# Byte rows for edge tiles, block counts in place of a histogram, eight load buffers in one stage of a graph network

### What is the reference?

```python
def _L1_gnn_ref(h, src, dst, theta_w, phi_w, fc1_w, bn0_g, bn0_b, bn1_g, bn1_b):
    n = h.shape[0]
    x_src = h[src]
    x_dst = h[dst]
    e = (x_dst - x_src) @ theta_w.T + x_src @ phi_w.T
    e = jax.nn.relu(_bn(e, bn0_g, bn0_b))
    e = e @ fc1_w.T
    e = jax.nn.relu(_bn(e, bn1_g, bn1_b))
    agg = jax.ops.segment_sum(e, dst, num_segments=n)
    cnt = jax.ops.segment_sum(jnp.ones((e.shape[0],), e.dtype), dst, num_segments=n)
    x = agg / jnp.maximum(cnt, 1.0)[:, None]
    return jax.nn.relu(x + h)
```

### What was edited?

1. The slot rows are also stored as bytes (`rows8`), and the edge-tile stage loads those. The comparison that makes the one-hot tiles then reads uint8 and writes bfloat16, as before.
2. A new phase counts the edges of each block only, from one-hot tiles of the high part; the histogram runs only if the edges are not sorted. The count of edges at each node comes from the output stage instead: a column of ones stands beside the 128 columns of each tile of values, so that the summing matmul has 129 columns, and ScalarE copies the extra column out once a window.
3. In the product stage the tiles loaded from `e_tiles` have a ring of eight buffers; before, they shared the ring of five with the other tiles.

```diff
+def phase_block_counts(nc, s, z, k, a, tag):
+    NB1, W = s.NB1, 16 * s.NB1
...
+        def hot(u, t0):
+            return nc.vector.tensor_tensor(hi1[u][:, :].rearrange("p (m v t) -> p m v t", m=2, t=8), iota,
+                                           a["hi"][:, bass.ds(t0, 16)].rearrange("p (m t) -> p m t", t=8).unsqueeze(2)
+                                           .broadcast_to([P, 2, NB1, 8]), ALU.is_equal).then_inc(made[u], 1)
+        def add(u):
+            for m in range(2):
+                last = nc.tensor.matmul(tot[:, :], ones_b[:, :], hi1[u][:, m * W // 2:(m + 1) * W // 2], start=False, stop=False)
+            last.then_inc(used[u], 1)
...
+                nc.vector.tensor_reduce(a["in_block"][:, :], tot[:, :].rearrange("p (b t) -> p b t", t=8), AX, ALU.add).then_inc(out, 1)
...
 def phase_histogram(nc, s, z, k, a, tag):
...
+                with if_disorder(dve, z, a):
+                    h.vector_start(dve)
...
 def phase_bucket_sort(nc, s, k, B):
...
+                    nc.gpsimd.dma_start(B.rows8[bass.ds(w, 1), :].rearrange("o (t e) -> (o t) e", e=P), rows8[:, :]).then_inc(stored, 16)
...
+                    nc.scalar.copy(rows8[:, :], rtp[0:2 * NT, :]).then_inc(rows_set, 1)
...
 def phase_edge_tiles(nc, s, k, B, PP, RP, e_tiles, stats):
...
-        buf = [sb(f"t_rows{n}", 2 * GE * (b - a), BF16) for n, (a, b) in enumerate(B.pieces)]
+        buf = [sb(f"t_rows{n}", 2 * GE * (b - a), U8) for n, (a, b) in enumerate(B.pieces)]
...
-                        load_piece(B, sp, w, m, buf[m], rows_in[m])
+                        load_piece(B, sp, w, m, buf[m], rows_in[m], B.rows8)
...
 def phase_fc_tiles(nc, s, k, B, fcT, sc, sh, e_tiles, stats, empty):
...
-    X = Ring(NQ, 4, True)
+    X, I = Ring(NQ, 4, True), Ring(NQ, 8)
...
-                        x = X.slot(q)
-                        sp.wait_ge(a_made[x], X.before(w, q) + 1)
+                        back, p = I.user_before(q)
+                        sp.wait_ge(a_made[X.slot(p)], X.before(w, p) + (1 + a0 + back * X.uses[X.slot(p)]))
...
 def phase_out_tiles(nc, s, k, B, fcs, shrow, sc, sh, e_tiles, acc, counts):
...
-                    nc.scalar.copy(acc[:, bass.ds(w * D, D)], sps[:, :]).then_inc(copied, 1)
+                    nc.scalar.copy(acc[:, bass.ds(w * D, D)], sps[:, 0:D])
+                    nc.scalar.copy(counts[:, bass.ds(w, 1)], sps[:, D:]).then_inc(copied, 1)
...
-                            last = nc.tensor.matmul(sps[:, :], oh[x][:, j * P:(j + 1) * P], zr[x][:, j * D:(j + 1) * D],
+                            last = nc.tensor.matmul(sps[:, :], oh[x][:, j * P:(j + 1) * P], zr[x][:, j * D1:(j + 1) * D1],
```

More of the change, by code:

```diff
@@ L20 @@
 U32 = mybir.dt.uint32
+U8 = mybir.dt.uint8
 ALU = mybir.AluOpType
@@ L385, in tensor_end, with _ @@
         self.nc.tensor.matmul(self.hist[:, :], zero[:, :], zero[:, 0:self.s.NB1], start=False, stop=True).then_inc(self.done, 1)
+def phase_block_counts(nc, s, z, k, a, tag):
+    NB1, W = s.NB1, 16 * s.NB1
+    with ExitStack() as ctx:
+        sb, ps, sem = scope(nc, ctx, k)
+        R = range(2)
+        hi1 = [sb(f"bc_hi{u}" + tag, W, BF16) for u in R]
+        ones_b, zero_b = sb("bc_ones" + tag, P, BF16), sb("bc_zero" + tag, W // 2, BF16)
+        tot = ps("bc_tot" + tag, W // 2)
+        made, used = [sem(f"bc_made{u}") for u in R], [sem(f"bc_used{u}") for u in R]
+        ready, done, out = sem("bc_ready"), sem("bc_done"), sem("bc_out")
+        n = z.TT // 16
+        iota = k["iota_8"][:, 0:8 * NB1].rearrange("p (v t) -> p v t", t=8).unsqueeze(1).broadcast_to([P, 2, NB1, 8])
+        def hot(u, t0):
[6 more added lines that the diff above has]
+            last.then_inc(used[u], 1)
+        with nc.Block() as block:
+            @block.vector
+            def _(dve):
+                nc.vector.tensor_copy(ones_b[:, :], k["ones"][:, :]).then_inc(ready, 1)
+                nc.vector.memset(zero_b[:, :], 0.0).then_inc(ready, 1)
+                nc.vector.memset(a["counts"][:, :], 0.0).then_inc(ready, 1)
+                for u in R:
+                    dve.sem_inc(used[u], 1)
+                with dve.Fori(0, n // 2) as i:
+                    for u in R:
+                        dve.wait_ge(used[u], i + 1)
+                        hot(u, (i * 2 + u) * 16)
+                for u in range(n % 2):
+                    dve.wait_ge(used[u], n // 2 + 1)
+                    hot(u, (n - 1) * 16)
+                dve.wait_ge(done, 1)
+                nc.vector.tensor_reduce(a["in_block"][:, :], tot[:, :].rearrange("p (b t) -> p b t", t=8), AX, ALU.add).then_inc(out, 1)
+                dve.wait_ge(out, 1)
+                dve.wait_ge(ready, 3)
+            @block.tensor
+            def _(pe):
+                pe.wait_ge(ready, 2)
+                nc.tensor.matmul(tot[:, :], zero_b[:, 0:P], zero_b[:, :], start=True, stop=False)
+                with pe.Fori(0, n // 2) as i:
+                    for u in R:
+                        pe.wait_ge(made[u], i + 1)
+                        add(u)
+                for u in range(n % 2):
+                    pe.wait_ge(made[u], n // 2 + 1)
+                    add(u)
+                nc.tensor.matmul(tot[:, :], zero_b[:, 0:P], zero_b[:, :], start=False, stop=True).then_inc(done, 1)
@@ L388, in phase_histogram, with if_disorder @@
+def if_disorder(eng, z, a):
+    return eng.If(eng.value_load(a["disorder"][0:1, 0:1], min_val=0, max_val=z.rows) > 0)
 def phase_histogram(nc, s, z, k, a, tag):
@@ L394, in _ @@
             def _(dve):
[L395 to L399, removed]
+                with if_disorder(dve, z, a):
+                    h.vector_start(dve)
+                    with dve.Fori(1, n + 1) as i:
+                        for u in range(2):
+                            h.vector_half(dve, i, u)
+                    h.vector_end(dve)
             @block.tensor
             def _(pe):
[L403 to L407, removed]
+                with if_disorder(pe, z, a):
+                    h.tensor_start()
+                    with pe.Fori(1, n + 1) as i:
+                        for u in range(2):
+                            h.tensor_half(pe, i, u)
+                    h.tensor_end()
 def phase_offsets(nc, s, z, k, a, L, tag):
@@ L442, in _ @@
             def _(pe):
-                nc.tensor.matmul(p1[:, 0:NB1], k["ones"][:, :], a["counts"][:, :], start=True, stop=True)
                 nc.tensor.matmul(p1[:, NB1:2 * NB1], k["after"][:, :], a["counts"][:, :], start=True, stop=True).then_inc(sums, 1)
@@ L457, in _ @@
                 dve.wait_ge(sums, 1)
-                c.step(nc.vector.tensor_copy(bc[:, :], p1[:, 0:NB1]))
+                c.step(nc.vector.tensor_copy(bc[:, :], a["in_block"][:, :]))
                 c.step(nc.vector.tensor_tensor_scan(inc[:, :], k["ones"][:, 0:NB1], bc[:, :], 0.0, ALU.mult, ALU.add))
@@ L785, in sort_state @@
     W = z.C * P
-    return dict(counts=L["counts"], first=sb("first", s.NB1), gblock=sb("gblock", z.NGS), block_rows=sb("block_rows", 4 * s.NB1 + 2, I32, 1),
+    return dict(counts=L["counts"], first=sb("first", s.NB1), in_block=sb("in_block", s.NB1), gblock=sb("gblock", z.NGS), block_rows=sb("block_rows", 4 * s.NB1 + 2, I32, 1),
                 rows=nc.dram_tensor("rows" + tag, [max(z.NGS * GE, W * P) + 16 * P + GE, 4], F32).ap(),
@@ L838, in __init__ @@
         self.rows, self.ends = dram("rows", [self.WM, 2 * self.NT * P], BF16), dram("ends", [self.WM * P, self.NT], BF16)
+        self.rows8 = dram("rows8", [self.WM, 2 * self.NT * P], U8)
         self.mask = dram("mask", [self.WM, self.NT * P], F32)
@@ L1479, in piece_of, with load_piece @@
     return next(n for n, (a, b) in enumerate(B.pieces) if a <= q < b)
-def load_piece(B, eng, w, n, buf, landed):
+def load_piece(B, eng, w, n, buf, landed, rows=None):
     a, b = B.pieces[n]
     end = min(b * GE, B.AT * P)
-    src = B.rows[bass.ds(w, 1), :] if not isinstance(w, int) else B.rows[w:w + 1, :]
+    rows = B.rows if rows is None else rows
+    src = rows[bass.ds(w, 1), :] if not isinstance(w, int) else rows[w:w + 1, :]
     eng.dma_start(buf[:, :].rearrange("p (f x) -> p f x", f=2)[:, :, 0:end - a * GE],
@@ L1516, in phase_bucket_sort @@
         rows, mask = sb("bs_rows", P, BF16, 2 * NT), sb("bs_mask", P, F32, NT)
+        rows8 = sb("bs_rows8", P, U8, 2 * NT)
         stp, rtp, nps = ps("bs_stp", P), ps("bs_rtp", P, BF16), ps("bs_nps", NT)
@@ L1545, in _ @@
                     pool.wait_ge(lst_set, w + 2)
-                    pool.wait_ge(rows_set, w + 1)
+                    pool.wait_ge(rows_set, w * 2 + 2)
                     pool.wait_ge(ends_set, w + 2)
@@ L1551, in _ @@
                     nc.gpsimd.dma_start(B.rows[bass.ds(w, 1), :].rearrange("o (t e) -> (o t) e", e=P), rows[:, :]).then_inc(stored, 16)
+                    nc.gpsimd.dma_start(B.rows8[bass.ds(w, 1), :].rearrange("o (t e) -> (o t) e", e=P), rows8[:, :]).then_inc(stored, 16)
                     nc.gpsimd.dma_start(B.ends[bass.ds(w * P, P), :], ends[:, :]).then_inc(stored, 16)
```

(74 more changed lines are left out.)

### What does the profiler show before the change?

How to read it: one execution, slowest core, us unless ns; L and a number is a source line. 1 busy time by engine, 2 the same in 40 slices (tenths; PEclk the granted TensorE clock), 3 DMA queues, 4 the chain that set the end, 5 groups by cost and what they waited for, 6 DMA issues and landing times. The chain is left out here.

```text
span 11174.6 us, 317325 instructions
## 1 busy us (share of the span) xinstructions
PE 8588.3 (77%) x97527; PEld 6963.3 (62%) x97675; DVE 8220.2 (74%) x17003; ACT 4504.9 (40%) x8976; POOL 1358.2 (12%) x1625
## 2 busy tenths in 40 slices
PE   6144667886888755899994888788899959949996
PEld 5132224664777644899993556433799956648886
DVE  7498777777999866666666666566788877788887
ACT  0021001112666411566663333476677746613333
POOL 0010000110000000566560000000000002200000
PEclk9855555555999855999997999899999979979998
DMA  1100000000444311333333998677455510000000
GB/s 39 13 0 11 4 4 9 11 11 25 160 162 162 123 36 33 116 125 122 123 123 119 306 311 309 226 239 237 133 145 145 145 48 5 5 3 3 3 3 13
DMA packets 617095, 1065.01 MB, mean 95 GB/s; under 512 B 132197, under 2 KB 226381, under 8 KB 617018
## 3 DMA queue, kind: packets, MB, share of 16 engines
q1 hardware_dynamic: 487514, 890.86, 25.3%
q10 hardware_dynamic: 121152, 162.43, 3.9%
q0 software_dynamic: 8352, 10.85, 0.3%
HBM read 869.33 MB, written 194.56 MB: 95 GB/s over the span
## 5 line engine op out<-in xcount | busy, mean ns | idle before, releaser
L2453 POOL TENSOR_TENSOR acc<-acc,m_sum 128x544 f32<-128x544 f32 (+1 forms) x637 | 810.4, 1272 | 1235.3 <-ACT m_sum L2420 1195.0
L2317 DVE TENSOR_TENSOR m_msg<-m_vps,m_msg 128x512 f32<-128x512 f32 (+1 forms) x637 | 427.4, 671 | 414.3 <-PE m_vps L2358 376.5
L2382 PE MATMUL m_sps<-m_msg,m_oh 128*128 128x136 f32 x4900 | 697.3, 286 | 0.0
L2572 DVE BATCH_NORM_STATS2 stats<-t_es 128x512 f32 (+1 forms) x637 | 429.2, 674 | 357.2 <-ACT t_es L2607 351.6
L2780 PE MATMUL u_sps<-u_r,u_oh 128*128 128x128 f32 x4900 | 655.9, 276 | 24.3 <-ACT u_r L2738 24.3
L1429 PE MATMUL sp_out_x<-x,sp_adj_x 128*128 128x128 f32 x4802 | 672.8, 284 | 0.0
L2585 PE MATMUL t_eps<-t_oht,p_parts 128*128 128x512 bf16 x1764 | 486.6, 381 | 237.9 <-DVE t_oht L1495 225.2
L1413 PE MATMUL sp_aps_x<-sp_ohw_x,sp_oh_x 128*128 128x128 bf16 x7350 | 537.4, 221 | 166.1 <-DVE sp_ohw_x L1380 166.0
L2022 PE MATMUL s_qps<-q_parts,s_oht 128*128 128x128 bf16 x7203 | 511.4, 220 | 199.2 <-DVE s_oht L1495 146.8
L2764 PE MATMUL u_zps<-fcs,u_a 128*128 128x128 f32 x4916 | 655.3, 276 | 6.7 <-ACT u_a L2732 6.7
L2663 PE MATMUL g_z<-g_a,fcT 128*128 128x512 f32 (+1 forms) x1274 | 596.7, 600 | 79.9 <-ACT g_a L2651 69.7
(11 more groups left out here) (587 smaller groups left out, 20571.0 us busy)
## 6 DMA issues: line engine op xcount, KB each, us to landing
u_e<-e_tiles SPq DMA_DIRECT2D x591, 256.0 KB, 2.8
e_tiles<-t_es ACTq DMA_DIRECT2D x588, 256.0 KB, 5.4
g_e<-e_tiles SPq DMA_DIRECT2D x588, 256.0 KB, 3.4
s_rows<-bucket_rows SPq DMA_DIRECT2D x148, 768.0 KB, 4.1
m_rows<-bucket_rows SPq DMA_DIRECT2D x148, 768.0 KB, 4.1
t_rows<-bucket_rows SPq DMA_DIRECT2D x148, 768.0 KB, 7.0
s_rows<-bucket_rows SPq DMA_DIRECT2D x49, 896.0 KB, 5.0
m_rows<-bucket_rows SPq DMA_DIRECT2D x49, 896.0 KB, 5.1
```

What stands on the lines that cost most here:

```text
L2382: last = nc.tensor.matmul(sps[x][:, at:at + M], oh[x][:, j * P:(j + 1) * P], msg[x][:, j * M:(j + 1) * M], start=True, stop=True)
L2453: nc.gpsimd.tensor_tensor(at, at, sums[x][:, 0:n * M], ALU.add).then_inc(added, 1)
L2572: nc.vector.bn_stats(stats[:, bass.ds(w * (NQ * 6) + q * 6, 6)], es[x][:, 0:B.held(q) * P]).then_inc(stat[x], 1)
```

### How fast was the old version?

| | before |
|---|---|
| time of the profiled execution | 11176.15 us |
| span in its profile | 11174.6 us |
| PE, DVE, ACT, POOL busy | 77%, 74%, 40%, 12% of the span |
| DMA | 1065.01 MB, mean 95 GB/s |
| edge-tile stage | about 6061 to 7100 us |
| product stage (`phase_fc_tiles`) | about 7169 to 7841 us |
| output stage (`phase_out_tiles`) | about 7890 to 9022 us |

### Faster or slower?

Change in run time: -3.8%.

The changed kernel takes 10747.72 us (median of 4 runs, 10746.49 to 10751.21), the kernel before beside it 11171.63 us: a ratio of 0.9621 with a 95% interval of 0.9604 to 0.9638. The profiled spans are 11174.6 and 10749.4 us, 425 us apart.

The account below looks back on a forecast made before the run. Stages run serially, so savings add: VectorE paced the histogram, transfers the edge tiles, load waits held the product stage, PE was busy in the output. 11173 - 145 - 125 - 95 + 22 = 10830 us, range 10760 to 10970.

Parts of the forecast that it names:

- All three gains: Savings forecast in three serial stages: histogram 145 us, edge tiles 125 us, product stage 95 us.
- the losses: Forecast costs: some 15 us in the output stage, perhaps 7 us in the sort.
- Edge tiles: Edge-tile stage: transfers bound its 1039 us at 309 GB/s; byte rows cut a quarter of traffic, saving 125 us.
- VectorE as the next limit: Edge-tile stage after: comparison about 650 ns plus statistics 694, some 1.4 us a group, 910 us with waits.
- The halving of the comparison's rate: Edge-tile stage: on bytes the comparison loses half its rate, 472 ns for 1024 elements becoming about 650 ns.
- Product stage: Eight buffers let loads run ahead, ending ScalarE's load waits (176 us); matmuls then set the pace; 95 us saved.
- the 577 us: Product stage: the pace that the matmuls set once loads run ahead, near 577 us.
- Histogram: Start of kernel: 104 tiles replace 208 pairs, 218 us becoming some 65, plus about 8 for phase and branch; 145 saved.
- The 0.57 us for a one-hot tile of 800 elements: Block counts: each of 104 new tiles takes about 0.57 us, some 65 us in all with waits.
- The forecast's 218 us: Histogram before: VectorE sets its pace with 208 pairs of one-hot tiles, 143.5 + 74.6 = 218 us.
- Output stage and sort: Extra column on half the output matmuls and a copy a window, some 15 us; sort's copy and store, perhaps 7.

### Why the prediction missed

It forecast 10830 us, 10760 to 10970; measured were 10748. All three gains were real and in the places named, and each was larger than forecast; the losses were smaller.

**Edge tiles: forecast 125 us, measured 159. This is the largest miss, and the step was wrong, not only its size.** The prediction said that before the change the transfers' rate bound the stage (309 GB/s, DMA engines 0.90 busy), and that after it VectorE would, with a comparison of about 650 ns and statistics of 694 and some waits, 910 us. Neither holds. What set the pace before was the ring of result buffers: each holds its tile until its store to DRAM has landed, and ScalarE waited 370 us for such landings. A window has 13 tiles; four of the five buffers are used three times in it, the fifth once. A store took 5.4 us to landing and the copy 0.6, so by an estimate from these medians a window takes at least 3 x (5.4 + 0.6) = 18 us, of 21.2 measured (1038.6 us for 49 windows); what makes up the other 3 us is not shown. Given seven buffers instead of five, and with the two-byte rows left as they were before the change, the stage fell from 1042 to 855 us at 375 GB/s: the rate had not been the limit, the buffers had. Byte rows helped because less row traffic lets each store land in 4.1 us; with two-byte rows put back alone, the stores took 5.4 us again and the kernel 10918 us. Byte rows were one of two remedies, and the other made them needless: with seven buffers the stage took 862 us with byte rows, no less than the 855 with two-byte rows.

**VectorE as the next limit: wrong as well.** The byte comparison is even longer than forecast, 737 ns for 1024 elements, yet the stage took 880 us and not 910. With the comparison back at 476 ns on the same traffic it took 892 us; with a third of the matmuls of TensorE's second product left out, 874. Either engine's saving went into waits for stores. With those waits gone (seven buffers) VectorE set no pace either: 862 us with byte rows and the comparison at 737 ns, 855 with two-byte rows and the comparison at 472. VectorE's busy time in the stage is 803 us where count times mean of its groups gives about 880 (587 x 0.737 + 587 x 0.691 + 43 us for the short groups): the durations of successive instructions overlap, and the prediction added durations and then waits on top. With seven buffers and byte rows that sum is 884 us, more than the whole stage of 862. Two rows of the kernel after show such a pair, the second starting at 6300.14 us while the first lasts to 6300.23:

```profile
6299.49 0.74 DVE L1562 TENSOR_SCALAR t_oht<-t_rows,iota_p 128x1024 bf16<-128x1024 uint8 x1
...
6300.14 0.69 DVE L2642 BATCH_NORM_STATS2 stats<-t_es 128x512 f32 x1
```

The halving of the comparison's rate was foreseen, and its price still set too low. Between 512 and 1024 elements it costs 0.27 ns an element with two-byte rows (336 and 472 ns) and 0.52 with bytes (469 and 737). From the two-byte times alone, 200 ns fixed and twice 0.27 ns an element would have given an estimate of 744 ns, and not 650. The Trainium skill, in "Vector Engine (DVE) Microarchitecture Reference", section 5.1 on performance modes, has for one-source operations such as this a mode of four results a cycle that asks for two-byte source and destination, and one of two results that sets no such condition on the types; this case's trace agrees, with a ratio of 1.97.

**Product stage: forecast 95 us, measured 116.** The mechanism was right: ScalarE's waits for loads fell from 197 us to 85. The size was off: the step that failed is the 577 us that the prediction took as TensorE's pace, without a working. TensorE's pace is lower: with seven buffers, arranged so that at least six tiles lie between two uses of one, the stage took 526 us, with TensorE busy for 528 of 532 us in that stretch. The eight buffers of the change stop short of that, because 13 groups a window make five of them come round after five tiles. That it is this distance that counts is read from the order of four rings, with four, one, five and six tiles at least between two uses of a buffer: 668, 697, 552 and 526 us.

**Histogram: forecast 145 us, measured 152.** The 0.57 us for a one-hot tile of 800 elements was measured at 574 ns, and the 104 of them stand in 68 us where the one-hot tiles before took 225. The forecast's 218 us for those came near by luck: it added durations that overlap (VectorE was busy for 193 us) and left out some 32 us of waits. This is read from the two traces; no run undid this part by itself.

**Output stage and sort: forecast 22 us lost, measured 5.** The column of ones costs nothing visible in the matmul: 276 ns before and after, at 128 and 129 columns. What is lost goes with one more copy a window (the first sums of a window wait 28.7 us for ScalarE in all, before 24.3) and smaller gaps. The sort's additional copy and store lie beside other work: 848.3 us against 847.9.

The main cause of the measured outcome is thus that three serial stages became shorter: the edge tiles by 159 us, the counting at the start by 152 and the product by 116. The counting has fewer one-hot tiles to make. In the other two, engines waited because too few tiles lay between two uses of a buffer while a transfer took 3.4 us (loads) or 5.4 us (stores) to land; the change shortened the landing in the one (fewer bytes, 5.4 to 4.1 us) and added buffers in the other (five to eight).

### What carries over to other kernels?

When DMA engines look 0.9 busy, ask which buffer waits for a landing before calling the rate a limit: time to landing plus use, times the uses of one buffer in a pass of the loop, is an estimate of the least time of a pass, and more buffers may do what fewer bytes do. Count the tiles between two uses at the loop's seam too: 13 divided by six leaves a remainder of one, so that the last tile of a pass and the first of the next share a buffer, and six buffers were slower than five. Durations of successive instructions on VectorE can't be added up to a pace; take the busy time of a stretch.

### What had not been expected of the hardware

- The mix of broadcast loads and stores reached 375 GB/s, with each store landing in 5.9 us, where the same mix through the smaller ring ran at 308 with 5.4 us. A longer time to landing did no harm where enough tiles lay between two uses of a buffer.
- Six load buffers took 697 us, the five of the kernel before 668, eight 552 and seven 526: the order is that of the smallest number of tiles between two uses (1, 4, 5 and 6), not of the count.
- One float32 column more, 129 in place of 128, left the mean of the matmul's records at 276 ns.
